# The first tile in halves, GpSimd on a part of the wall adds, and the last tiles in two banks: an 8-core attention kernel

## What was changed

The steps at the start are put in another order: ScalarE makes wa_col and adds up the products of one piece of entities, two products of entities stand behind the spread of end on TensorE and two among the first counts, and the sum ent_part is gone. The first tile's reached, low_row, m_row, m_wall, z, prob and product are made in two halves of 256 columns. GpSimd makes m_wall for 13 of the 32 tiles, one tile at a time, and the terms called uniform. Nearly all level tiles are laid by ScalarE, which scales the sums of the later groups too. The sums of the last two tiles are made by halves of the columns, the second half into another bank, and the steps after them run by halves. WARM has other numbers. The diff, cut to its core:

```diff
-LOADS = (4, 4, 4, 4, 8, 4, 4)
-PIECES = (8, 10, 10, 4)
-WALL_SLOT = (-1, -1, 1, 3, 7, 9, 11)
-LEV_SLOT = (0, 0, 5, 13)
-MAX_SLOT = (0, 3, 8, 16)
-REACH_SLOT = (-1, -1, 0, 11)
-LEVELS_BY_DVE = (0, 1, 2, 3, 12, 13, 14, 15, 16, 17, 18, 19)
-EARLY_BY_DVE = 4
-LEVELS_BY_ACT = (4, 5, 6, 7, 8, 9, 10, 11, 20, 21, 22, 23, 24, 25, 26, 27, 28, 29, 30, 31)
-EARLY_BY_ACT = 8
-LEVELS_SLOT = (0, 1, 2, 4, 5, 6, 7, 8, 9, 9, 10, 10)
-COPY_AFTER = 3
-TURN_AFTER = 6
-TAKE_AFTER = 8
-CHUNKS = (2, 2, 2, 2, 2, 2, 4, 2, 2, 4, 4, 2, 2)
-LAG = 1
-WARM = (5, 3, 2, 3, 1, 2)
+LOADS = (4, 4, 4, 4, 4, 4, 4, 4)
+PIECES = (8, 8, 10, 6)
+ROWS_BY_ACT = 1
+QUAD = 4
+BY_DVE = (4, 0, 3, 2, 3, 2, 2, 3)
+WALL_AT = (-1, -1, 2, 3, 6, 8, 10, 11)
+COUNT_AT = (-1, 0, 3, 3, 6, 8, 10, 11)
+REACH_AT_PE = (-2, -1, 4, 11)
+REACH_AT_DVE = (-2, 0, 4, 13)
+REACHED_BEFORE = (-2, 1, 4, 12)
+LOW_BEFORE = (-2, 2, 5, 13)
+LEV_AT = (-2, 2, 5, 12)
+MAX_AT = (0, 3, 7, 16)
+QUAD_AT = (0, 4, 8, 10, 16, 20, 20, 25)
+LEVELS_BY_DVE = (0, 1)
+EARLY_BY_DVE = 2
+LEVELS_SLOT_DVE = ()
+LEVELS_BY_ACT = (2, 3, 4, 5, 6, 7, 8, 9, 10, 11, 12, 13, 14, 15, 16, 17, 18, 19, 20, 21, 22, 23, 24, 25, 26, 27, 28, 29, 30, 31)
+EARLY_BY_ACT = 6
+BEFORE_LOOP = 4
+LEVELS_SLOT = (1, 1, 1, 1, 2, 2, 2, 2, 4, 6, 6, 6, 6, 6, 7, 8, 8, 8, 9, 9)
+COLS_AT = (-2, 4, 7, 14)
+RESCALE_AFTER = (-2, 3, 10, 30)
+COPY_AFTER = (6, 10, 19)
+TURN_AT = (7, 13, 22)
+TAKE_AT = (14, 21, 27)
+ENT_SUM_AT = 3
+BARE_AT = 21
+UNIFORM_AFTER = 26
+SCALE_AFTER = (15, 23, 30)
+X_LESS_AT = 13
+APART = 2
+TURN_END_AT = 31
+WARM = (7, 3, 4, 1, 1, 1)
...
+            for t in range(TILES):
+                if by_pool(t):
+                    g = GROUP_OF[t]
+                    pool.wait_ge(m_made, done(g))
+                    pool.wait_ge(walls_made, LOAD_OF[t] + 1)
+                    pool.wait_ge(m_wall_made, walls_added(t))
+                    if t >= YR:
+                        pool.wait_ge(z_made, done(t - YR))
+                    nc.gpsimd.tensor_tensor(m_wall[:, t % YR, :], m_row[:, g % 2, :], tile_of(wall, t),
+                                            ALU.add).then_inc(m_wall_by_pool, 1)
+                if t == UNIFORM_AFTER:
+                    pool.wait_ge(bare_made, 1)
+                    pool.wait_ge(ent_sum_made, 2)
+                    nc.gpsimd.tensor_tensor(uniform[:, :, :], bare[:, :].unsqueeze(2).to_broadcast([P, CH, FE]),
+                                            ent_sum[:, :].unsqueeze(1).to_broadcast([P, CH, FE]),
+                                            ALU.mult).then_inc(uniform_made, 1)
+            pool.wait_ge(scaled_made, (G - 2) * CH)
+            pool.wait_ge(uniform_made, 1)
+            nc.gpsimd.tensor_tensor(scaled[:, :, :], scaled[:, :, :], uniform[:, :, :], ALU.add).then_inc(uniform_added, 1)
...
+            def make_first_max(n):
+                part = HALVES[n]
+                dve.wait_ge(top_mm, 2)
+                dve.wait_ge(low_row_made, n + 1)
+                nc.vector.scalar_tensor_tensor(out=m_row[:, 0, part], in0=low_row[:, part], scalar=low_width[:, :], in1=top[:, part],
+                                               op0=ALU.add, op1=ALU.max).then_inc(m_made, 1)
...
+            def make_first_z(n):
+                part = HALVES[n]
+                dve.wait_ge(m_made, n + 1)
+                nc.vector.tensor_tensor(m_wall[:, 0, part], m_row[:, 0, part], wall[:, part], ALU.add).then_inc(m_wall_made, 1)
+                dve.wait_ge(m_wall_made, n + 1)
+                nc.vector.scalar_tensor_tensor(out=z[:, 0, part], in0=s1p[:, part], scalar=s2_kink[:, 0:1], in1=m_wall[:, 0, part],
+                                               op0=ALU.max, op1=ALU.subtract).then_inc(z_made, 1)
+
...
+            dve.wait_ge(row_mm, 1)
+            multiply(0)
+            add_up(0)
+            multiply(ROWS_BY_ACT)
+            for n in range(2, NP):
                 multiply(n)
                 add_up(n)
-            dve.wait_ge(s2_made, NP)
+            dve.wait_ge(s2_made, NP - 1)
+            dve.wait_ge(s2_by_act, PIECES[ROWS_BY_ACT])
...
-            build_walls(1)
-            for t in LEVELS_BY_DVE[EARLY_BY_DVE:]:
-                lay_levels(t)
-            total_reach(1)
-            dve.wait_ge(ent_loaded[NP - 1], 16)
-            nc.vector.tensor_reduce(ent_part[:, :], ent[:, 2 * PER:TILES, 0:F].rearrange("p t f -> p f t"), AX_X,
-                                    ALU.add).then_inc(ent_part_made, 1)
+            nc.vector.memset(ent_sum[:, F:FE], float(P * TILES)).then_inc(ent_sum_made, 1)
+            if WALL_AT[1] < 0:
+                build_walls(1)
             dve.wait_ge(low_width_made, 1)
             dve.wait_ge(s2_kink_made, 1)
             dve.wait_ge(s1p_mm, 1)
+            for n in range(2):
+                make_first_max(n)
+                make_first_z(n)
+            add_walls(1, 1)
...
+                    if MAX_AT[g] == t:
+                        make_max(g)
+                for q in range(1, TILES // QUAD):
+                    if QUAD_AT[q] == t:
+                        if BY_DVE[q]:
+                            add_walls(q * QUAD, BY_DVE[q])
                 if t >= ZR:
-                    dve.wait_ge(prob_made, t - ZR + 1)
-                dve.wait_ge(m_wall_made, CHUNK_OF[t] + 1)
-                nc.vector.scalar_tensor_tensor(out=z[:, t % ZR, :], in0=s1p[:, :], scalar=s2_kink[:, t:t + 1],
-                                               in1=m_wall[:, t % YR, :],
-                                               op0=ALU.max, op1=ALU.subtract).then_inc(z_made, 1)
-                for v in range(NL):
...
+            dve.wait_ge(last_turned, 1)
+            dve.wait_ge(uniform_added, 1)
+            nc.vector.tensor_tensor(acc[:, :, :], turned[:, 0:CH * FE].rearrange("p (c f) -> p c f", f=FE), scaled[:, :, :],
+                                    ALU.add).then_inc(last_made, 1)
+            for n in range(2):
+                at = n * CH // 2
+                part = slice(at, at + CH // 2)
+                if n == 1:
+                    dve.wait_ge(last_turned, 2)
+                    nc.vector.tensor_tensor(acc[:, part, :], lev[:, 0:CH // 2 * FE].rearrange("p (c f) -> p c f", f=FE),
+                                            acc[:, part, :], ALU.add).then_inc(last_made, 1)
+                dve.wait_ge(last_made, n + 1)
+                nc.vector.reciprocal(rden[:, part].unsqueeze(2), acc[:, part, F:FE]).then_inc(rden_made, 1)
...
+            act.wait_ge(wa_mm, 1)
+            nc.scalar.activation(wa_col[:, :], lev[0:F, 0:1], ACT.Copy, scale=1.0 - ALPHA).then_inc(wa_col_made, 1)
+            act.wait_ge(ent_wa_made, ROWS_BY_ACT + 1)
+            for t in range(PIECE_AT[ROWS_BY_ACT], PIECE_AT[ROWS_BY_ACT + 1]):
+                nc.scalar.activation(ent_row[:, t - PIECE_AT[ROWS_BY_ACT], :], ent_wa[:, t, :], ACT.Copy, accum_out=s2[:, t:t + 1]).then_inc(s2_by_act, 1)
...
+            def scale_sums(g):
+                act.wait_ge(acc_made, g)
+                act.wait_ge(rescale_made, g)
+                for c in range(CH):
+                    nc.scalar.activation(scaled[:, c, :], acc[:, c, :], ACT.Copy, scale=rescale[:, g, c:c + 1]).then_inc(scaled_made, 1)
...
             act.wait_ge(sums_turned, G - 1)
+            act.wait_ge(last_sums, 1)
+            nc.scalar.copy(numer_sb[:, :], numer[(G - 1) % 2][0:FE, :]).then_inc(last_copied, 1)
+            act.wait_ge(last_sums, 2)
+            nc.scalar.copy(numer_end[:, :], numer[G % 2][0:FE, HALVES[1]]).then_inc(last_copied, 1)
+
             for n in range(2):
-                part = slice(n * N_I // 2, (n + 1) * N_I // 2)
-                nc.scalar.copy(numer_sb[:, part], numer[(G - 1) % 2][0:FE, part]).then_inc(sums_copied, 1)
-
-            act.wait_ge(h_made, CH)
-            nc.scalar.activation(eh[:, :, :], h[:, :, :], ACT.Exp).then_inc(eh_made, 1)
+                part = slice(n * CH // 2, (n + 1) * CH // 2)
+                act.wait_ge(h_made, (n + 1) * CH // 2)
+                nc.scalar.activation(eh[:, part, :], h[:, part, :], ACT.Exp).then_inc(eh_made, 1)
...
-                                 start=n == 0, stop=False, skip_group_check=True)
-
-            def add_part():
-                pe.wait_ge(ent_part_made, 1)
-                nc.tensor.matmul(turned[:, 0:F], ones[:, :], ent_part[:, :], start=False, stop=True,
-                                 skip_group_check=True).then_inc(ent_sum_mm, 1)
...
             pe.wait_ge(consts_made, 4)
             warm(WARM[0])
             pe.wait_ge(w_loaded, 16)
-            nc.tensor.matmul(aux[:, F:2 * F], wa[:, F + 1:F + 2].to_broadcast([F, P]), wa[:, 0:F], start=True, stop=True)
-            nc.tensor.matmul(aux[0:F, 0:2], wa[:, 0:F], wa[:, F:F + 2], start=True, stop=True).then_inc(wa_mm, 1)
+            nc.tensor.matmul(aux[:, F:2 * F], wa[:, F + 1:F + 2].to_broadcast([F, P]), wa[:, 0:F], start=True,
+                             stop=True).then_inc(row_mm, 1)
```

(135 more changed lines are left out.)

178 lines of the change are left out of this document (87 added, 91 removed).

## The program it belongs to

```python
Wh = item_embs @ W                    # item_embs is x, 4096 x 64
We = entity_embs @ W                  # 4096 x 64
scores = (Wh @ a1)[:, None] + (We @ a2)[None, :]
e = jnp.where(scores > 0, scores, 0.2 * scores)
e = jnp.where(adj > 0, e, -9e15)      # adj 4096 x 4096, about 1 in 2048 is set
h_prime = softmax(e, axis=1) @ entity_embs + item_embs
return layernorm(x + elu(h_prime), axis=-1)
```

## Baseline

| | |
|---|---|
| time, median of 3 runs | 77.15 us (76.38 to 77.99) |
| time of the profiled execution | 76.91 us |
| its span on the slowest core | 75.0 us |
| TensorE busy (matmuls) | 58.8 us, 78% |
| VectorE busy | 58.7 us, 78% |
| ScalarE busy | 38.5 us, 51% |
| GpSimd busy | 4.7 us, 6% |
| share of the chain that ended last | TensorE 52%, VectorE 25%, issue 7%, ScalarE 6%, DMA 5% |
| mean granted TensorE clock, slowest core | 0.954 |

### One profiled run, no edit

How to read it: one execution, slowest core, us unless ns; L and a number is a source line. 1 busy time by engine, 2 the same in 40 slices (tenths; PEclk the granted TensorE clock), 3 DMA queues, 4 the chain that set the end, 5 groups by cost and what they waited for, 6 DMA issues and landing times.

```text
span 75.0 us, 779 instructions; the slowest of 8 cores (73.7 to 75.0 us)
## 1 busy us (share of the span) xinstructions
PE 58.8 (78%) x214; PEld 20.3 (27%) x214; DVE 58.7 (78%) x131; ACT 38.5 (51%) x74; POOL 4.7 (6%) x14
## 2 busy tenths in 40 slices
PE   3849999678973999989999989938699599982000
PEld 1144322133341243413355334211132032212000
DVE  3009991599999999999995984999999999606970
ACT  0600000096607945499895179067693477912730
POOL 4049500000000000000000000000000000000000
PEclk9999999999998579999999999999999999999955
DMA  0998999999999999970000000000000000000001
GB/s 0 232 204 165 179 170 153 162 170 175 179 173 170 179 159 181 168 131 7 9 0 0 0 4 0 0 0 0 0 0 0 0 0 9 0 0 0 0 4 70
DMA packets 2037, 5.73 MB, mean 76 GB/s; under 512 B 304, under 2 KB 688, under 8 KB 1904
## 3 DMA queue, kind: packets, MB, share of 16 engines
q0 software_dynamic: 1008, 4.19, 34.1%
q1 hardware_dynamic: 800, 1.08, 7.2%
q10 hardware_dynamic: 224, 0.40, 1.9%
HBM read 9.73 MB, written 0.13 MB: 131 GB/s over the span
## 4 chain that ended last, share of the span: by engine, by line
PE 52%; DVE 25%; issue 7%; ACT 6%; DMA 5%; DVEq 1%; ACTq 0%
PE numer L618 26%; PE absent L576 10%; DVE z L392 7%; DVE m_wall L307 6%; DMA wa<-w_a 5%; PE numer L524 3%; ACT prob L490 3%; PE turned L529 3%; PE s1p L545 3%; PE top L546 2%; DVE m_row L299 2%; ACT low_row L468 2%; PE lev L591 1%; DVE acc L327 1%; DVE thermo L282 1%
## 5 line engine op out<-in xcount | busy, mean ns | idle before, releaser
L618 PE MATMUL numer<-prob,ent 128*65 128x512 f32 x64 | 32.1, 617 | 4.5 <-ACT prob L490 4.3
L490 ACT ACTIVATE prob<-z,s_bias 128x512 f32<-128x512 f32 x32 | 22.4, 721 | 13.6 <-DVE z L392 13.5
L392 DVE SCALAR_TENSOR_TENSOR z<-s1p,s_kink,m_wall 128x512 f32<-128x512 f32 x32 | 22.8, 744 | 0.3
L455 ACT ACTIVATE thermo<-steps_row,s_next 128x128 bf16<-128x128 bf16 x20 | 6.9, 388 | 11.9 <-DVE s_next L356 11.9
L618 PEld LDWEIGHTS numer<-prob,ent 128*65 128x65 f32 x64 | 7.7, 140 | 19.4 <-ACT prob L490 14.3
L307 DVE TENSOR_TENSOR m_wall<-m_row,wall 128x1024 bf16<-128x1024 bf16 (+1 forms) x13 | 10.5, 807 | 0.1
L576 PE MATMUL absent<-wall,thermo 128*128 128x512 bf16 x32 | 8.9, 411 | 0.2 <-DVE wall L287 0.2
L524 PE MATMUL numer<-ones_bf 128*128 128x512 bf16 x16 | 6.5, 535 | 1.2 <-DVE eps L265 1.2
L287 DVE TENSOR_SCALAR wall<-adj 128x2048 bf16<-128x2048 bf16 (+1 forms) x7 | 5.3, 760 | 0.0
L576 PEld LDWEIGHTS absent<-wall,thermo 128*128 128x128 bf16 x32 | 3.1, 103 | 5.8 <-issue 1.8
L257 POOL DMA_DIRECT2D adj<-adj_t x7 | 3.9, 580 | 3.1 <-DMA ent<-ent_rows 3.1
(11 more groups left out here) (86 smaller groups left out, 45.6 us busy)
## 6 DMA issues: line engine op xcount, KB each, us to landing
adj<-adj_t POOLq DMA_DIRECT2D x6, 512.0 KB, 14.6
adj<-adj_t POOLq DMA_DIRECT2D x1, 1024.0 KB, 21.6
ent<-ent_rows SPq DMA_DIRECT2D x2, 325.0 KB, 5.7
ent<-ent_rows ACTq DMA_DIRECT2D x1, 260.0 KB, 3.7
ent<-ent_rows SPq DMA_DIRECT2D x1, 130.0 KB, 6.8
xt<-x_t ACTq DMA_DIRECT2D x1, 128.0 KB, 4.0
xr<-x_rows SPq DMA_DIRECT2D x1, 128.0 KB, 9.7
out<-y_out SPq DMA_DIRECT2D x1, 128.0 KB, 1.7
```

The costliest lines, as they stand in the source:

```text
L392: nc.vector.scalar_tensor_tensor(out=z[:, t % ZR, :], in0=s1p[:, :], scalar=s2_kink[:, t:t + 1], in1=m_wall[:, t % YR, :], op0=ALU.max, op ...
L455: nc.scalar.activation(thermo[:, t, :], steps_row[:, :], ACT.Relu, bias=s2_next[:, t:t + 1], scale=-1.0).then_inc(thermo_by_act, 1)
L490: nc.scalar.activation(prob[:, t, :], z[:, t % ZR, :], ACT.Exp, bias=s2_bias[:, t:t + 1]).then_inc(prob_made, 1)
L618: mm = nc.tensor.matmul(numer[g % 2][0:FE, :], ent[:, t, :], prob[:, t, :], start=t == START[g], stop=t == START[g + 1] - 1)
```

## Forecast, written ahead of the run

Bounds in turn: the start up to the first product, VectorE feeding TensorE tile by tile, then TensorE with its backlog. 77.15 - 3.0 (start) - 3.0 (loop), 0 at the end, gives 71.2 us, range 67.5 to 75.3.

## Measured

Run time went down by 4.9%.

The changed kernel takes 73.66 us (median of 4 runs, 72.87 to 74.89) against 76.91 us before (4 runs). The ratio is 0.951, with a 95% interval of 0.939 to 0.963: faster by 5%. Run once more on another occasion it took 73.44 us against 76.63 us, ratio 0.961 (0.958 to 0.964). Medians are over all runs; the ratios leave out runs in which one die's cores ran longer at a lower granted clock.

A forecast was written before the change was run, and what follows sets the result against it.

The forecast's parts named there:

- The loop, 3.0 us: Products of 32 tiles: relieving late VectorE of work makes TensorE the limit, counted as 3.0 us of a gap of about 8.
- 4.5 us less on VectorE: In the loop: 13 of 32 tiles' wall adds go to GpSimd, sparing VectorE 4.5 us.
- 3 us more for level tiles and rescaling: In the loop: level tiles and rescaling of sums go to ScalarE, sparing VectorE 3 us.
- The end, 0: Steps at the end: VectorE in halves costs about 0.9 us more but begins about 0.9 us earlier, so 0.
- The start, 3.0 us: Up to the first product: earlier spread 1.1 us, dropped entity sum about 1.2, halved first tile 0.7, together 3.0 us.
- the spread of end: At the start on TensorE: moving non-urgent entity products behind this spread was put at 1.1 us gained.
- the forecast's side remark: At the start: if TensorE's clock stays low, about 1.5 us of the gain is lost.
- the sum ent_part: At the start: dropping the 1.98 us sum of entities, whose tail held m_row back, gains about 1.2 us.
- the first tile in halves: At the start: halving the first tile overlaps four steps of about 0.7 us each, counted as 0.7 us gained.
- The way to a slower kernel: In the loop: 13 GpSimd adds each delay VectorE or z 0.7 us, 9 us in all, giving 80 us; slower: 0.06.

## Review

### Why the prediction was right in its direction, and where it was off

The main cause of the measured outcome is GpSimd's share of the wall adds. With m_wall for all 32 tiles back on VectorE, in pieces of up to four tiles, and nothing else altered, the kernel took 76.62 us (75.41 and 76.37 in its two faster runs) against 76.63 us for the kernel before and 73.44 us for the changed one; the stretch from the first product of the loop to the last took 42.82 us on every core to within 0.02 us, against 40.39 us. That is the slowest core; on the median core y_out was ready 4.0 us sooner than before, 2.0 us of it by these adds. What the rest of the change gained at the start, 1.4 us, the split end lost again, 1.25 us inside the loop and 0.42 us behind it.

The forecast was 71.2 us, a gain of 6.0 us; 73.66 us were measured, a gain of 3.3 us. It summed 3.0 us at the start, 3.0 us in the loop and nothing at the end.

- **The loop, 3.0 us.** Measured 3.1 us on the median core (43.49 to 40.39 us), and 2.4 us against the cores of before whose granted clock stayed at 1.00. The reason given was right: VectorE fed the products late, and 13 adds were taken from it. Its size was forecast as 4.5 us less on VectorE, and 3 us more for level tiles and rescaling. The run without GpSimd's adds shows what these 13 adds were worth: VectorE's adds cost 10.2 us there instead of 6.7, its walls 0.95 us less, and its busy time in the loop was 2.5 us longer, the loop 2.43 us. Of the other 3 us most was no part of the loop, as in the kernel before VectorE laid its 12 level tiles between 15.0 and 18.5 us, ahead of the first product. TensorE came to run without a gap, as forecast (idle for 0.05 us between 25.9 and 58.3 us on one core), but VectorE stayed as full, idle for 0.7 us up to the last z. On six of eight cores 0.7 us of the measured 3.1 went with a stretch of low granted clock near 25 us, 0.50 to 0.64 between 23 and 26 us on these. The forecast did not count it, and that the loop came out at 3.1 is to this extent luck; two cores of sixteen had such a stretch in the changed kernel, at 1.1 us each.
- **The end, 0.** This term was wrong. The end by halves was priced at 0.9 us more work on VectorE against 0.9 us of earlier begin. With the whole end of the kernel before put back the kernel took 72.08 us, 1.4 us less; counted from the first product of the loop, VectorE had begun the end only 0.17 us earlier by halves, and took 1.84 us longer over it. The early begin failed on TensorE: it waits 0.30 us for the last prob and 0.39 us for a copy of 0.58 us, and the last half product stands behind the turning of the first bank, so that the last product ends 1.25 us later. And VectorE, working in order, takes the second half up only when the first half's steps are done.
- **The start, 3.0 us.** This was mis-sized: 1.43 us were measured at the first product. Of its three terms, the spread of end was to come 1.1 us earlier, and did not move (12.94 and 13.00 us). The step that failed is that only products that are not urgent stood ahead of it. s1p stands ahead too, and it now waited for xt, which was asked for later, because ScalarE first waits for VectorE's constants: 7.63 us against 6.50. With that wait taken away s1p began at 6.41 us, the spread at 11.77, and the time was 72.96 us, 0.949 of the kernel before instead of 0.961. Behind the spread the moved entity products then cost what the forecast had left out: they ran 3.3 us, mostly at the slower rate, and the first count came 1.2 us later behind the spread than before. At the full rate their four passes would take about 1.9 us (an estimate from one pass of 0.59 us and steps of 0.43 us in the same timeline), so the forecast's side remark, that a start at a low clock would cost about 1.5 us, came true here for 1.4 us of it. The two other terms, 1.2 us for the sum ent_part and 0.7 us for the first tile in halves, were too low together: from the first count to m_row it took 1.60 us less (4.25 to 2.65 us), and from m_row to the first product 1.13 us less (3.12 to 1.98). No run takes the two apart, nor shows what it gave that VectorE's level tiles went from this stretch to ScalarE.
- **The way to a slower kernel**, GpSimd's adds holding VectorE up by 0.7 us each, did not come about: one of eight walls was held up by 0.67 us and one by 0.28, z not at all (740 and 744 ns), and an add of three tiles took 1.02 us instead of 0.95.

That these entity products could simply be moved away would have been wrong as well. With them away from the first count the kernel took 75.34 us: TensorE idled 1.56 us instead, and the next products ran at half the rate, 1.89 us for four instead of 1.03. With products of constants in that gap it took 74.81 us, not clearly less, and the count ran at the full rate on three cores of eight.

Not settled is which part of the rest of the loop (level tiles and scaling on ScalarE, the order on TensorE) paid for the 1.25 us that the split end cost inside it. Without GpSimd's adds the loop of the changed kernel, split end and all, is just as long as before on the cores whose clock stayed at 1.00, 42.82 and 42.80 us, so this rest gained about as much.

### What to carry to other kernels

Where one engine feeds the rest tile by tile, an idle engine that is four times slower at a step can still take a part of it, here 13 of 32 tiles. Count as saved what the feeding engine is spared net within the stage that it limits: here 2.5 us of the 4.5 that the adds alone promised, and the loop lost 2.4. Before work by halves is put at an end, follow the second half through every queue: it gains nothing if its product stands behind a step that waits for the first half. And a product that only seems to be in the way at the start may be what brings TensorE to its full rate; look at the length of the products behind it before it is moved.

### What the runs showed of the hardware that was not expected

- The page's granted clock did not tell the rate at the start. On core 0 of the kernel with the entity products away from the first count it was 1.00 from 14 to 18 us, while a product of 512 columns took about 430 ns there and 215 in the changed kernel. On core 5 of the same execution it was 0.50, with products of the same length. The stretches of core 0, and the second one of core 5 (us, busy us and instructions by engine, PEclk, DMA share, GB/s):

```profile
14.00:16.00 2.00, 0.61 (x5) 0.40 (x6) 1.86 (x10) 1.13 (x4) 0.00 (x0) 1.00 1.05 143
16.00:18.00 2.00, 2.00 (x5) 1.04 (x6) 1.06 (x7) 0.80 (x4) 0.00 (x0) 1.00 1.06 160
...
16.00:18.00 2.00, 2.00 (x5) 0.97 (x4) 0.80 (x3) 0.80 (x4) 0.00 (x0) 0.50 1.05 179
```

- The Trainium skill, TensorE: Matmul & The Clock Gate, section "Wait — 56ns, not 53.3ns?", gives 426.7 ns from start to start for 512 columns at 1.2 GHz and 215.7 at 2.4. The trace agrees: four bf16 products of the first count took 1.89 us where TensorE had idled and 1.03 where it had not, a step of 0.43 and of 0.22 us, where one product alone is shown with 0.59 and 0.38 us: (1.89 - 0.59) / 3 and (1.03 - 0.38) / 3.
- The same kernel runs at two rates on different cores of one execution. With the entity products away and the gap filled with products of constants, the first count took 1.04 us on three cores and 1.91 on five, and m_row came at 17.9 to 20.4 us.
- A wall on VectorE and an add on GpSimd lengthen each other where they meet. Of the changed kernel's eight walls six took 0.68 us, and the two that met a GpSimd add 0.96 and 1.35 us; GpSimd's add took 1.15 us alone and 1.6 us where it met one of these walls.
